# Three weight buffers instead of two in the dense expert layer of a fused two-layer model

### What does this kernel compute?

```python
pe = softmax(posembed @ pos_w + pos_b)
y = _moe_mlp(hidden_states, sg_w, su_w, sd_w)            # shared
for i in range(16):
    gate_feature = hidden_states * pe[i] @ gate_w + gate_b
    gate_weight, gate_idx = top_k(gate_feature, 96)       # of 192, in order
    gate_weight = softmax(gate_weight)
    gathered = take_along_axis(hidden_states, gate_idx)
    y = y + _moe_mlp(gathered * gate_weight, eg_w[i], eu_w[i], ed_w[i])
# _moe_mlp(x, g, u, d) = silu(x @ g) * (x @ u) @ d
```

### What does the change do?

The weights get three buffers. A load waits for the down product of three pairs before, not two. Since eight pairs don't divide by three, the buffer is chosen by the running number of the pair over all tiles, in the two products too.

```diff
-NG, NE, EPAIRS = 2, E0 // 2, E0 // 2
+NG, NE, EPAIRS, WB = 2, E0 // 2, E0 // 2, 3
...
-        expert_w = [sb(f"moe_expert_w{u}", [H2, 2, 4 * D]) for u in range(2)]
+        expert_w = [sb(f"moe_expert_w{u}", [H2, 2, 4 * D]) for u in range(WB)]
...
+            weights_in = semaphores(nc, inner, "moe", " ".join(f"weights_in{u}" for u in range(WB)))
...
-            weights_in = (weights_in0, weights_in1)
...
-                            if n >= 2:
-                                before = divmod(n - 2, EPAIRS)
+                            if n >= WB:
+                                before = divmod(n - WB, EPAIRS)
                                 sp.wait_ge(downed, mlp_count(before[0], before[1] + 1) + 1)
-                            sp.dma_start(expert_w[n % 2][:, :, :], dram["expert_w"][2 * k:2 * k + 2, :, :].rearrange(
-                                "e p n -> p e n")).then_inc(weights_in[n % 2], 16)
+                            sp.dma_start(expert_w[n % WB][:, :, :], dram["expert_w"][2 * k:2 * k + 2, :, :].rearrange(
+                                "e p n -> p e n")).then_inc(weights_in[n % WB], 16)
...
-                            pe.wait_ge(weights_in[w % 2], 16 * (w // 2 + 1))
+                            pe.wait_ge(weights_in[w % WB], 16 * (w // WB + 1))
...
-                                    last = nc.tensor.matmul(out, expert_w[(k - 1) % 2][:, h, (2 * a + j) * H2:(2 * a + j + 1) * H2],
+                                    last = nc.tensor.matmul(out, expert_w[(t * EPAIRS + k - 1) % WB][:, h, (2 * a + j) * H2:(2 * a + j + 1) * H2],
...
-                                    expert_w[(k - 1) % 2][:, j // 2, col:col + H2]
+                                    expert_w[(t * EPAIRS + k - 1) % WB][:, j // 2, col:col + H2]
```

More of the change, by code:

```diff
@@ L811, in moe_phase @@
                 "inverted used weighed turned unturned upped silued multiplied downed")
-            (weights_in0, weights_in1, total_taken, centred, squared, varied, rooted, tail_inverted, tail_scaled, mixed1,
+            weights_in = semaphores(nc, inner, "moe", " ".join(f"weights_in{u}" for u in range(WB)))
+            (total_taken, centred, squared, varied, rooted, tail_inverted, tail_scaled, mixed1,
              mixed_silued, mixed2, updated) = semaphores(
-                nc, inner, "moe", "weights_in0 weights_in1 total_taken centred squared varied rooted tail_inverted "
+                nc, inner, "moe", "total_taken centred squared varied rooted tail_inverted "
                 "tail_scaled mixed1 mixed_silued mixed2 updated")
-            weights_in = (weights_in0, weights_in1)
             STEP = NG * NST
```

### What does the profiler show before the change?

How to read it: one execution, slowest core, us unless ns; L and a number is a source line. 1 busy time by engine, 2 the same in 40 slices (tenths; PEclk the granted TensorE clock), 3 DMA queues, 4 the chain that set the end, 5 groups by cost and what they waited for, 6 DMA issues and landing times. The chain is left out here.

```text
span 2716.8 us, 25152 instructions
## 1 busy us (share of the span) xinstructions
PE 1504.4 (55%) x7802; PEld 1212.2 (45%) x7802; DVE 1987.7 (73%) x2215; ACT 1564.4 (58%) x2749; POOL 957.6 (35%) x825
## 2 busy tenths in 40 slices
PE   6898010345344445344344354354675899659994
PEld 4665000234233334334333343343665677458883
DVE  4673999999999999999999999998930277401111
ACT  1232676876877877877867867877741333123331
POOL 2100445544545544544544544544420000031112
PEclk7756555565566665665665665665655755679997
DMA  3002300011011011011011011010111000056662
GB/s 93 1 0 69 99 0 0 0 35 35 0 35 35 5 30 35 9 27 35 9 27 35 9 31 31 9 35 27 35 44 44 0 0 0 33 197 261 237 246 92
DMA packets 51117, 132.38 MB, mean 49 GB/s; under 512 B 8743, under 2 KB 31117, under 8 KB 46670
## 3 DMA queue, kind: packets, MB, share of 16 engines
q1 hardware_dynamic: 33918, 59.06, 7.9%
q0 software_dynamic: 8192, 68.12, 6.6%
q10 hardware_dynamic: 8912, 4.09, 0.6%
HBM read 115.18 MB, written 16.07 MB: 48 GB/s over the span
## 5 line engine op out<-in xcount | busy, mean ns | idle before, releaser
L915 POOL TENSOR_TENSOR moe_less_by<-moe_pairs 128x512 f32<-128x512 f32 (+11 forms) x648 | 823.5, 1271 | 1057.5 <-DVE moe_pairs L1282 860.4
L1279 DVE COPY_PREDICATED moe_pairs<-moe_swap,moe_pairs 128x1024 f32<-128x1024 int32 (+11 forms) x648 | 833.5, 1286 | 74.0 <-ACT moe_swap L1209 72.7
L1282 DVE COPY_PREDICATED moe_pairs<-moe_swap,moe_held 128x1024 f32<-128x1024 int32 (+13 forms) x648 | 798.5, 1232 | 22.3
L1207 ACT ACTIVATE moe_held<-moe_pairs 128x1024 f32<-128x1024 f32 (+13 forms) x648 | 658.5, 1016 | 238.2 <-DVE moe_pairs L1282 235.7
L1209 ACT ACTIVATE moe_swap<-moe_less_by 128x512 f32<-128x512 f32 (+11 forms) x648 | 385.8, 595 | 151.8 <-POOL moe_less_by L915 148.6
L966 PE MATMUL moe_mlp_ps<-moe_picked_t,moe_expert_w 96*96 96x128 f32 (+1 forms) x1056 | 232.3, 393 | 391.0 <-DVE moe_product L1238 375.4
L966 PEld LDWEIGHTS moe_mlp_ps<-moe_picked_t,moe_expert_w 96*96 96x96 f32 x1056 | 201.9, 254 | 412.8 <-DVE moe_product L1238 394.0
L930 PE MATMUL moe_gate_ps<-early_gate_e,normed 97*128 97x384 f32 (+1 forms) x272 | 178.3, 807 | 186.8 <-ACT moe_pairs L1073 110.6
L983 PE MATMUL moe_total_ps<-moe_product,moe_expert_w 96*96 96x128 f32 (+1 forms) x1152 | 225.3, 379 | 93.5 <-DVE moe_product L1238 93.5
L983 PEld LDWEIGHTS moe_total_ps<-moe_product,moe_expert_w 96*96 96x96 f32 x1152 | 206.6, 248 | 112.6 <-DVE moe_product L1238 112.5
L930 PEld LDWEIGHTS moe_gate_ps<-early_gate_e,normed 97*128 97x128 f32 (+1 forms) x272 | 80.1, 324 | 236.4 <-ACT moe_pairs L1073 120.1
(11 more groups left out here) (235 smaller groups left out, 2066.4 us busy)
## 6 DMA issues: line engine op xcount, KB each, us to landing
ex_w<-in_ex_w POOLq DMA_DIRECT2D x34, 1764.5 KB, 10.0
moe_expert_w<-in_expert_w SPq DMA_DIRECT2D x72, 576.0 KB, 4.3
x_slots<-zeros SPq DMA_DIRECT2D x1, 4992.0 KB, 17.3
y_slots<-zeros SPq DMA_DIRECT2D x1, 4992.0 KB, 33.3
ex_x<-x_slots POOLq DMA_DIRECT2D x34, 96.0 KB, 7.5
y_slots<-ex_y ACTq DMA_DIRECT2D x34, 96.0 KB, 1.7
patches<-in_patches SPq DMA_DIRECT2D x2, 864.0 KB, 8.6
out<-ex_h_rows SPq DMA_DIRECT2D x2, 384.0 KB, 3.0
```

What stands on the lines that cost most here:

```text
L915: nc.gpsimd.tensor_tensor(by, high[:, 0], low[:, 0], ALU.subtract).then_inc(compared, 1)
L1207: nc.scalar.activation(dst, low[:, :, 0:alive], ACT.Copy).then_inc(marked, 1)
L1279: nc.vector.copy_predicated(low, spread(flags.unsqueeze(1), [P, 2, blocks, span]), high).then_inc(lowered, 1)
L1282: nc.vector.copy_predicated(high[:, :, 0:alive], spread(flags[:, 0:alive].unsqueeze(1), [P, 2, alive, span]), aside).then_inc(swapped, 1)
```

### How fast was the old version?

| | before |
|---|---|
| median of three runs | 2717.63 us (2715.86 to 2719.1) |
| the profiled execution's own time, and its span | 2718.47 us, 2716.8 us |
| VectorE busy | 1987.7 us, 73% |
| ScalarE busy | 1564.4 us, 58% |
| TensorE busy with matmuls | 1504.4 us, 55% |
| mean granted TensorE clock | 0.625 |
| loads of expert weights | 72 of 576.0 KB, median 4.3 us to landing |

### What was predicted before the run?

VectorE's sort was taken to set the dense layer's pace, and exposed weight loads to hold up TensorE in the last token tile. 2717.6 - 22.6 gives 2695 us, range 2687 to 2700.

### Did it help?

The edit saved 0.73% of the run time.

The changed kernel takes 2699.07 us (median of 4 runs, 2697.94 to 2701.72), the kernel before took 2718.36 us beside it (4 runs). The ratio is 0.9927, with a 95% interval of 0.991 to 0.9945: about 20 us less (15 to 24).

What follows compares the result with a forecast made beforehand.

Steps and rivals of the forecast that it cites:

- the whole gain into the closing: Last token tile's expert pairs: six rounds with load waits, 58.75 us together, should shrink to 36.1 us, 22.6 us less.
- none into the sorting stretch: Dense expert layer while VectorE sorts and sets the pace: earlier weight loads gain nothing there.
- the one round without a wait: Last token tile: 6.02 us (2018.28 to 2024.30), taken for all six rounds; loads land in about 4.3 us, 1.7 to spare.
- a rise to 2.4 GHz: Last token tile: the granted clock might rise once TensorE has no gaps, a few us more gain, left out of the sum.
- all that follows hangs on this chain, so the end moves with it: Norm, second attention and router behind the dense expert layer: the end moves with the 22.6 us gained.
- The slow case of the prediction: Second attention's projections: 40 us at clock 0.88 become 70 us at 0.50, 30 us more, about 2725 us; slower: chance 0.03.

### Why was the prediction right, and by what it missed?

**The cause.** The kernel is faster because the weight loads of the last token tile's pairs 2 to 7 go out one round earlier, so TensorE no longer waits about 4.2 us for each. Before, six such waits took 25.4 us of idle time; with the change there is none, and the six rounds shrink from 58.75 to 36.12 us, 22.6 us less. The difference to 25.4 us is the wait for ScalarE's copy of the turned tokens, 0.45 us in each round, which the longer wait had covered. With the third buffer in place but each load waiting as before the change, the kernel took 2718.81 us, no less than the kernel before (2718.34); with only these six loads early, 2694.66 us; with three of them early, 2708.45 us, half the gain.

**Where it acts.** The prediction put the whole gain into the closing, the stretch after the last sort in which the last tile's products run alone, and none into the sorting stretch. That held: with the loads of the sorting stretch left at the old wait, nothing was lost, and the closing took the same 50.1 us as with the full change. While the sort ran, TensorE never waited for one of these loads in the trace before, so an earlier issue had nothing to buy there.

**The size of a round.** The prediction took the one round without a wait, 6.02 us, for all, and expected the loads to keep up. They did: all six rounds took 6.02 us, and the closing fell by 22.6 us (72.7 to 50.1), as summed.

**The clock in the closing.** The prediction left a rise to 2.4 GHz out of its sum, since the dense rounds before the first wait showed none. It stayed at 0.50 (1.2 GHz) over the 36.12 us, though TensorE was busy for 33.40 of them. The Trainium skill, "TensorE: Matmul & The Clock Gate", section "HAM oscillation — how this bites in real kernels", tells of a kernel with short groups of matmuls between waits for DMA, in which every wait brought the low clock back, and advises a loop order that does more of the products ahead of such a wait, so that the clock stays high. The trace here doesn't bear that out for the clock: with the waits gone it stayed at 0.50, and the closing gained the waiting time alone.

**The step that was mis-sized: "all that follows hangs on this chain, so the end moves with it".** The forecast was 2695 us, 22.6 us less than before; measured were 2699.07 us, about 20 us less, just under 1 us inside the upper end of the range. The closing gave what the sum said; by the profiles, the miss lies in taking the time behind it as unchanged. From the end of the closing to the router's last matmul the kernel before took 274.0 us, the changed kernel 278.1 us in one profile and 276.8 us in another. Much of that is clock: in the second attention's score loop the granted clock rose from 0.50 to 1.00 for three short times before, twice and once in the two profiles after, and each rise is worth 1.7 us (the loop took 159.6, 161.3 and 163.0 us). From the output projection to the router's last matmul the first profile after took 52.1 us where it took 49.2 us before, the second 49.7 us. The slow case of the prediction, the second attention's projections losing their clock for 30 us, did not come: 30 us of them ran at 0.94 and 0.95 in the two profiles after, at 0.93 before. Whether the removed waits cost these rises or they differ by chance is not shown: the loss is no larger than the spread of the runs, and the interval of the gain (15 to 24 us) holds the 22.6 us. Beside it lies the spread of the start: the closing began anywhere from 2010.5 to 2018.3 us in six profiles, whatever was done to the loads, so one pair of profiles could not size a term of 2 or 3 us.

### What carries over to other kernels?

In this kernel two buffers hid a load only where other work stood between the last reader of a buffer and the first reader of its next content. Where TensorE's queue went straight from one to the other, each load showed nearly its full time to landing, and the third buffer was worth 3.8 us per round for loads of 4.3 us. Here a round of 6.02 us was longer than a load; a shorter round was not tried. Look for it where the work that used to run beside it ends: the page of the profile named 4.3 us to landing for 72 loads, and only six of them cost anything. The Trainium skill, "DMA: Bandwidth & Descriptors", section "Rules for kernel authors", says to issue a DMA early, compute, and wait for it late; the trace agrees, 25.4 us of waits against none.

### What did the runs show of the hardware that had not been expected?

For 36.12 us TensorE was busy 92% of the time, and the granted clock stayed at 0.50; in the projections of the second attention, 30 us behind the closing, it reached 0.93 to 0.97 in every profile.

In the second attention's score loop, where TensorE was busy for 149.5 of 159.7 us, the clock stood at 0.50 but for short rises to 1.00, each worth 1.7 us. There were three in both profiles with all six waits and two or one in the four with waits removed. The two profiles of the changed kernel differ by one rise with nothing edited, so a difference of that size between two profiles need not come from the edit.
